# Causal attention whose key blocks are taken from outside inwards, so that wide and narrow slots alternate

### Which function is being tuned?

```python
mod = (_silu(L0_c) @ L0_wmod).reshape(L0_c.shape[0], 6, 1, -1)
sa, ca, ga, sb, cb, gb = (mod[:, 0], mod[:, 1], mod[:, 2], mod[:, 3], mod[:, 4], mod[:, 5])
...
h = _layernorm(x, axis=-1) * (1 + ca) + sa
x = x + ga * _L0_attn_ref(h, ...)      # causal softmax(Q K^T / 4) V, then W_o
h = _layernorm(x, axis=-1) * (1 + cb) + sb
x = x + gb * _L0_ffn_ref(h, ...)       # (h W1^T + b1) W2^T + b2, one pair per batch
```

### What does the change do?

Within a half the key blocks are taken as first, last, second, last but one, and so on: 0, 3, 1, 2 in the first half (widths 512, 128, 384, 256) and 0, 7, 1, 6, 2, 5, 3, 4 in the second (512, 128, 512, 256, 512, 384, 512, 512). Before they were taken in rising order (512, 384, 256, 128, and 512 five times, 384, 256, 128). The last step of a half closes the accumulation in `u`. V's tiles of the next batch, each of two blocks, come in the order 0, 3, 1, 2 with slots one later, and the one that is left to the first slot of the next batch is tile 2 instead of tile 3. The dealing of the maxima follows the new widths, by the same code.

```diff
-    steps = [(qh, kb) for qh in range(QH) for kb in range((qh + 1) * QB)]
+    def outside_in(n):
+
+        return [i // 2 if i % 2 == 0 else n - 1 - i // 2 for i in range(n)]
+
+    steps = [(qh, kb) for qh in range(QH) for kb in outside_in((qh + 1) * QB)]
     NST = len(steps)
...
-    V = [("v", i) for i in range(T // 2)]
+    V = [("v", i) for i in (0, 3, 1, 2)]
...
-    place("pre", (43, 44, 46), V[:-1])
+    place("pre", (44, 45, 47), V[:-1])
...
                 for j in range(GH):
                     last = mm(u[j * VC:(j + 1) * VC, q0:NQ], vs[:, kb, g * GH + j, :], prob[:, n % 2, j, q0:NQ],
-                              start=(kb == 0), stop=(kb == (qh + 1) * QB - 1), skip_group_check=True)
+                              start=(kb == 0), stop=(n + 1 == NST or steps[n + 1][0] != qh), skip_group_check=True)
```

### Where does the old version spend its time?

The page is one execution under the profiler, slowest core; times in us unless marked ns, Lnnn a source line. Parts: engine busy times, 40 slices in busy tenths (PEclk is TensorE's granted clock), DMA queues, the critical chain, the costliest instruction groups (busy, mean ns, idle before and its releaser), DMA issues.

```text
span 1504.3 us, 24761 instructions
## 1 busy us (share of the span) xinstructions
PE 1315.6 (87%) x8744; PEld 647.2 (43%) x8744; DVE 1117.8 (74%) x3284; ACT 772.9 (51%) x1106; POOL 332.1 (22%) x291
## 2 busy tenths in 40 slices
PE   2579989898998999989998999989998999989965
PEld 2224334444553445444544445544454445534434
DVE  5588767878778787778777787778878687768513
ACT  1216656465545565546564565445654565555630
POOL 5300330116001350015301260013501062010103
PEclk9769989999999999999999999999999999999987
DMA  2770286506762175604864086511865057520141
GB/s 86 135 147 30 62 151 120 111 11 128 152 143 59 44 156 118 137 29 90 149 144 101 1 148 167 112 55 55 148 144 107 29 110 145 114 87 11 36 117 38
DMA packets 99468, 147.73 MB, mean 98 GB/s; under 512 B 17608, under 2 KB 53896, under 8 KB 99344
## 3 DMA queue, kind: packets, MB, share of 16 engines
q1 hardware_dynamic: 99344, 146.15, 45.5%
HBM read 102.31 MB, written 34.62 MB: 91 GB/s over the span
## 4 chain that ended last, share of the span: by engine, by line
PE 62%; DVE 26%; issue 5%; DMA 3%; POOL 1%; SPq 1%; ACT 1%; DVEq 0%; ACTq 0%; POOLq 0%
PE sm L996 15%; PE u L1029 13%; PE st L1013 11%; DVE sm L735 8%; DVE mx L739 5%; DVE xn L721 4%; PE sc L963 3%; PE sc L978 3%; PE sc L983 3%; PE sc L942 2%; PE st L1011 2%; PE sc L935 2%; DVE mx L735 2%; PE sc L939 2%; PE sc L946 2%
## 5 line engine op out<-in xcount | busy, mean ns | idle before, releaser
L633 ACT ACTIVATE prob<-st 128x1024 f32<-128x1024 f32 (+3 forms) x768 | 590.4, 813 | 431.6 <-PE st L1013 428.1
L735 DVE CUSTOM_DVE_ANT_0 sm<-sm,mask_qk 128x128 f32<-128x128 f32 (+3 forms) x1024 | 484.0, 511 | 145.1 <-PE sm L996 138.9
L996 PE MATMUL sm<-ks,qs 96*128 96x512 bf16 (+3 forms) x1536 | 457.7, 339 | 118.4 <-DVE mx L735 78.3
L1013 PE MATMUL st<-qs,ks 99*128 99x512 bf16 (+3 forms) x1536 | 414.9, 332 | 0.6 <-ACT prob L633 0.5
L739 DVE TENSOR_REDUCE mx<-sm 128x1 f32<-128x512 f32 x512 | 336.2, 686 | 55.0 <-PE sm L996 53.3
L1029 PE MATMUL u<-prob,vs 128*32 128x512 f32 (+3 forms) x3072 | 329.2, 502 | 3.0 <-ACT us L621 2.7
L996 PEld LDWEIGHTS sm<-ks,qs 96*128 96x128 bf16 x1536 | 138.4, 98 | 411.3 <-DVE mx L735 220.5
L1011 PE MATMUL st<-mask_kq,ident_b 128*128 128x128 bf16 x1024 | 209.3, 224 | 7.7 <-DMA qs<-mrow 7.7
L1013 PEld LDWEIGHTS st<-qs,ks 99*128 99x128 bf16 x1536 | 151.4, 100 | 119.7 <-issue 21.5
L524 POOL TENSOR_TENSOR rstd<-var,half 128x8 f32<-128x8 f32 x16 | 26.3, 1643 | 656.2 <-DVE var L715 656.2
L735 DVE DVE_READ_ACCUMULATOR2_ANT mx<- 128x1 f32 x1024 | 142.6, 139 | 0.0
(11 more groups left out here) (124 smaller groups left out, 1038.7 us busy)
## 6 DMA issues: line engine op xcount, KB each, us to landing
parts_scratch<-parts SPq DMA_DIRECT2D x32, 768.0 KB, 7.4
qs<-parts_scratch SPq DMA_DIRECT2D x192, 128.0 KB, 4.7
ks<-parts_scratch SPq DMA_DIRECT2D x192, 128.0 KB, 7.4
w<-L_ffn_W_dram SPq DMA_DIRECT2D x16, 1024.0 KB, 5.3
xa<-L_attn_x_dram SPq DMA_DIRECT2D x8, 1024.0 KB, 5.7
uc<-us SPq DMA_DIRECT2D x128, 64.0 KB, 2.4
w<-L_attn_x_dram SPq DMA_DIRECT2D x8, 1024.0 KB, 5.7
w<-inv_scratch SPq DMA_DIRECT2D x16, 512.0 KB
```

The lines of the kernel that those rows point to most:

```text
L633: nc.scalar.activation(prob[:, n % 2, 2 * pair:2 * pair + 2, q0:NQ], st[:, pair, :, q0:NQ], ACT.Exp, scale=SCALE).then_inc(s["exped"], 1)
L735: last = nc.vector.tensor_tensor_reduce(out=scores, in0=scores, in1=mask_qk[:, NQ - w:NQ], scale=1.0, scalar=LOWEST, op0=ALU.add, op1=ALU. ...
L996: last = mm(sm[:, n % 2, j * w:(j + 1) * w], qs[0:ROWS, h, qb * P:(qb + 1) * P], ks[0:ROWS, h, k0:k0 + w], start=True, stop=True)
L1013: last = mm(st[:, pair, j, q0:NQ], ks[:, h, kb * P:(kb + 1) * P], qs[:, h, qh * NQ + q0:(qh + 1) * NQ], start=not diagonal, stop=True, ski ...
```

### How long did it take before?

| | |
|---|---|
| time, median of 3 runs | 1509.59 us (1506.3 to 1510.71) |
| the profiled execution: time | 1506.01 us |
| its span | 1504.3 us |
| mean granted TensorE clock | 0.957 |
| busy: TensorE, VectorE, ScalarE, GpSimd | 87%, 74%, 51%, 22% |
| chain that ended last: TensorE, VectorE | 62%, 26% |

### What happened to the run time?

Change in run time: +1.6%.

| | before | after |
|---|---|---|
| time, median | 1509.25 us (1506.3 to 1510.71) | 1533.03 us (1527.42 to 1535.89) |
| ratio, 95% interval | | 1.0156 (1.0123 to 1.0188) |
| the profiled execution: time, span | 1506.01, 1504.3 us | 1527.42, 1525.7 us |
| mean granted TensorE clock | 0.957 | 0.963 |

What follows compares the result with a forecast made beforehand. TensorE was taken to bound the kernel, VectorE close behind. VectorE's shortage in wide slots, 13 us with half hidden by the two banks, added 6 us, V's order nothing: 1516 us, 8 times in 10 between 1488 and 1543 us.

Steps and rivals of the forecast that it cites:

- the new order of V's tiles costs nothing: V's projection tiles: reordering them costs 0 us, as one of four still lands in the next batch.
- The prediction's sum: Row maxima on VectorE: short slots rise from 0.8 to 1.2 us a group, 13 us over 32 groups, half hidden: +6 us.
- the four slots of a group where the forecast put the shortage: First half's 384 block and three wide ones: VectorE short by 0.4 + 0.2 + 0.4 + 0.2 = 1.2 us a group.
- the expected 2.45 us: Wide slot after a 128-column block: takes about 2.45 us, while VectorE needs 2.84 us for four maxima, 0.4 us short.
- The other side: Layernorm on VectorE: even mix lets it catch up, a third of 103 us waiting goes, about 1475 us; faster 0.37.
- The 7.7 us for the rows of the maxima: TensorE's wait for the maximum rows: 7.7 us before, left where it is.

### Why was the prediction right in its direction and wrong in its size and reason?

**What was measured.** The change made the kernel 1.6% slower, 1509 to 1533 us. The forecast was 1516 us, slower by 6 us, with a range of 1488 to 1543 us: the direction held, the size was a quarter of what came. That the direction held was luck, since the time went to other places than the forecast named.

**The main cause that was isolated: V's order.** The prediction said that the new order of V's tiles costs nothing. This is the step that failed. The change puts one of V's tiles into slot 45 of the 48 slots of a batch, behind the transpose of the row maxima, and both use the one bank `sc`. VectorE empties the bank only after the maxima that are ahead of it, so V's matmuls wait about 1.4 us in each of seven batches, 9.9 us in all, where they had not waited at all. With V's new slots alone, key blocks in rising order, the kernel took 1520 us against 1509 us: 0.8%, half of the whole loss. The prediction counted how many tiles land in which batch, and did not look at what else the new slots hold. The other way round shows less: with that tile moved out of slot 45 the changed kernel took 1528 us, not clear of the noise from its 1533 us, since other slots became longer, as told below.

**The mechanism that it put instead was not the cause.** The prediction's sum was that maxima dealt out by a slot's own width leave VectorE short in wide slots that follow narrow ones, 13 us, half of it hidden, hence 6 us. This term came to nothing: TensorE's waits for VectorE ahead of the maxima were 102.8 us before and 100.3 us after. In the four slots of a group where the forecast put the shortage they were 0.73 us after the change and 0.71 us in the slots of the same numbers before (means over six batches). A wide slot after a 128-column block took 2.37 us, close to the expected 2.45 us, but it had three maxima and not four, and did not stall. Dealing them by what a slot really holds did bring the changed kernel to 1512 us, but with the error of the dealing doubled it took 1531 us, no more than with the plain one. By stretches of a batch, the better dealing gained only in slots 9 to 20 (47.6 to 45.1 us); elsewhere it changed nothing (129.7 and 129.8 us). Doubling the error did cost there (131.5 us), so the effect exists, and is too small to be seen at the size that the change gives it.

**What those slots hold.** In slots 10 and 11 GpSimd multiplies the attention output for 4.7 us, and instructions of VectorE that read and write SBUF are held up beside it: after the change two layernorm tiles took 4.66 us in place of 0.72 us, and TensorE waited 3.73 us for the maxima behind them. TensorE's granted clock was then 0.5 for 3.4 us; in the kernel before it was 0.5 for 6.8 us, around a wait of 4.27 us. Which instructions are hit depends on where VectorE is just then, so that a shift of the maxima can move the time by several us. With the multiply made to wait for layernorm, the changed kernel took 1500 us. But this is not what the change costs: the kernel before pays it too, on the splitting of the row maxima (layernorm's tiles and the two steps of the splitting took 81.8 us of VectorE's time before and 85.1 us after, 58.6 and 64.2 us with the multiply moved), and with the same edit it took 1496 us against 1513 us. It is why repairs did not add up: with V's tile out of slot 45, slots 9 to 20 became 1.17 us longer per batch, about 0.8 us of it (an estimate) because their granted clock fell from 0.958 to 0.942.

**What is left.** Without slots 9 to 20 the change costs 4.7 us a batch. V's new slots alone cost 2.3 us of it in the kernel before (125.0 to 127.3 us), 1.4 us as the wait ahead of V. Some 0.8 us is more waiting for ScalarE to copy `u` out (5.8 us in the whole trace): the slot after the first wide one is now the narrowest, so that TensorE comes to the weighting earlier. The outside-in order in the first half alone cost nothing (0.9995), so that the second half's order, or the two together, make up the remainder. A candidate for it is ScalarE's exponentials: the waits of TensorE's weight loads for them grew from 37.6 to 66.3 us with the change, and stayed at 38.5 us with V's new slots alone and 37.4 us with the first half alone. No run tested this, and weight loads overlap with matmuls: some 1.6 us of the 4.7 us, a third, stay open.

**The other side.** That the even mix of widths would let VectorE catch up, and save a third of 103 us of waiting, did not come: those waits moved by 2.5 us. The 7.7 us for the rows of the maxima fell to 4.1 us, where no change was forecast.

### What carries over to other kernels?

When a task is moved to another slot, look at what stands there already and which buffer it uses: two tasks on a single bank in one slot make TensorE wait for the engine that drains the first, here 1.4 us each time; the placement cost 0.8% of the kernel. When a repair gives back the whole loss, test it with the error doubled and in the kernel before as well, since a shift of a few us between two engines can give or take as much as the change itself. An account of the time by stretches, the same in all kernels, shows whether a repair acts where its reason says; with the granted clock beside each stretch it shows also which part of a gain is clock.

### What did the runs show of the hardware?

A multiply of GpSimd on two SBUF operands holds up some instructions of VectorE for all of its length, and others not at all. Beside it, layernorm's `TENSOR_SCALAR` from SBUF to SBUF (0.41 us by itself) took 2.3 us, the cast of 32 x 128 elements 1.98 us in place of 0.21 us, and an SBUF `TENSOR_TENSOR` 2.33 us in place of 0.28 us, each ending with one of the two multiplies; masked maxima, whose scores are in PSUM, took 0.58 us beside it and 0.55 us ahead of it. The multiply kept its 4.7 us for two. The Trainium skill states this, in "SBUF — State Buffer", section "Who interferes with whom": VectorE's second pair of ports is GpSimd's, an exclusive lock, which `tensor_scalar` and casts can take in their 2-port modes, and whose read side is needed for a second SBUF input, while an instruction with one SBUF input at most outside those modes does not contend. The trace agrees in all four cases, though it does not show the modes themselves. Moving the multiply behind layernorm's tiles, to where VectorE's maxima read PSUM, was worth 33 us in the changed kernel and 17 us in the one before.

TensorE's granted clock was 0.5 (1.2 GHz) for 6.8 us in the kernel before around a wait of 4.27 us, and for 3.4 us in the changed kernel behind a wait of 3.73 us, and 1.0 (2.4 GHz) on either side; a score matmul of 512 columns took 0.63 us in such a stretch and 0.38 us outside it. With the multiply moved, the changed kernel's clock stayed at 1.0 over slots 9 to 20 of all six batches.
